# Routing by groups of tiles, the experts' output with tokens on partitions, and one block for the fold of the butterflies and the second combination

### Which function is being tuned?

```python
def _L0_ffn_ref(x, gate_w, gate_b, w1, b1, w2, b2):
    ...
    C = int(math.ceil(T * K / E * CF))
    logits = xt @ gate_w + gate_b
    probs = jax.nn.softmax(logits, axis=-1)
    top_w, top_i = jax.lax.top_k(probs, K)
    w = top_w / jnp.sum(top_w, axis=-1, keepdims=True)
    flat_e = top_i.reshape(-1)
    oh = jax.nn.one_hot(flat_e, E, dtype=jnp.int32)
    pos_all = jnp.cumsum(oh, axis=0) - 1
    pos = jnp.take_along_axis(pos_all, flat_e[:, None], axis=1)[:, 0]
    valid = pos < C
    ...
    xe = jnp.zeros((E, C, D), x.dtype).at[flat_e, pos_d].add(x_rep, mode='drop')
    he = jax.nn.gelu(jnp.einsum('ecd,edf->ecf', xe, w1) + b1[:, None, :], approximate=False)
    ye = jnp.einsum('ecf,efd->ecd', he, w2) + b2[:, None, :]
    y_flat = ye[flat_e, jnp.minimum(pos, C - 1)] * valid[:, None].astype(x.dtype)
    y = (y_flat.reshape(T, K, D) * w[..., None]).sum(axis=1)
...
x = x + 0.5 * _L0_ffn_ref(_layernorm(x), ...)      # mixture of experts
x = x + _L0_attn_ref(_layernorm(x), ...)           # linear attention
x = x + 0.5 * _L0_ffn_ref(_layernorm(x), ...)      # mixture of experts
x = x + 0.5 * _L1_ffn_ref(_layernorm(x), ...)      # butterfly FFN
x = x + _L1_attn_ref(_layernorm(x), ...)           # window attention
x = x + 0.5 * _L1_ffn_ref(_layernorm(x), ...)      # butterfly FFN
```

### What was edited?

The routing runs over eight groups of four tiles. Each engine goes through the groups in turns with a lag for each step: moments of the layer norm, normalising, picking, placing, scattering. The count of earlier picks is kept as a running sum in `before` and added by a second matmul. The scatters read the normalised tiles, of which there are four groups of buffers; the blocks for the layer norm's statistics go.

In the experts the hidden values are the stationary operand of the second product, in three tiles of 128, 128 and 64 rows, and `w2` moves with 256 columns; the transposes back and the copies `yT` go, and VectorE adds the bias from PSUM, tile by tile.

The second combination moves into the block of the fold, with eight buffers for gathered tiles, and VectorE alternates between the two. The first combination stays as it was.

```diff
+        before = ph.sb("before", [P, NT + 1, E])
...
+            for g in range(G if first else 0):
+                sp.dma_start(x_res[:, tiles_of(g), :], x_in[:, g * GW:(g + 1) * GW, :].rearrange(
+                    "a (t p) d -> p (a t) d", p=P)).then_inc(group_loaded[g], 16)
+                if g == 0:
+                    sp.dma_start(gw[:], gate_w.rearrange("(k p) e -> p k e", p=P)).then_inc(gate_loaded, 16)
+                    sp.dma_start(gb[:], gate_b.partition_broadcast(P)).then_inc(gate_loaded, 16)
...
+        def in_turn(steps):
+            last = max(lag for lag, _ in steps)
+            for i in range(G + last):
+                for lag, step in steps:
+                    if 0 <= i - lag < G:
+                        step(i - lag)
...
+            def norm_moments_of(g):
+                ts = tiles_of(g)
+                if first:
+                    dve.wait_ge(group_loaded[g], 16)
+                    for j in range(GT):
+                        token_stats(nc, stats, x_res, GT * g + j).then_inc(stats_done, 1)
+                    dve.wait_ge(stats_done, GT * (g + 1))
...
+            def normalise(g):
+                dve.wait_ge(rstd_ready, g + 1)
+                if g >= SOURCES:
+                    dve.wait_ge(scattered[g % SOURCES], sw_landed(g // SOURCES - 1, 2 * GT))
                 for j in range(GT):
                     t = GT * g + j
...
+            def pick(g):
...
+                link(nc.vector.tensor_tensor(logits[:], pL[p][:], spread(gb[:], 1, GT), ALU.add))
+                for k, src in ((0, logits), (1, work2)):
+                    link(nc.vector.reduce_max(best[p][:, k, :], src[:], AX.X))
+                    link(nc.vector.tensor_tensor(equal[:], src[:], spread(best[p][:, k, :], 2, E), ALU.is_equal))
+                    link(nc.vector.tensor_tensor(work[:], equal[:], rev, ALU.mult))
...
+                for j in range(GT):
+                    t = GT * g + j
+                    ins = nc.vector.tensor_tensor(before[:, t + 1, :], before[:, t, :], picked[p][:, j, :], ALU.add)
+                    if j < GT - 1:
+                        link(ins)
...
+            def put(g):
...
+                order(nc.vector.tensor_tensor(here[:], hot[p][:], spread(pC[p][:], 1, 2), ALU.mult))
+                order(nc.vector.reduce_sum(place[:], here[:], AX.X))
...
+                nc.vector.tensor_tensor(scatter_row[:, ts, :].rearrange("p t k -> p k t"), row[:],
+                                        cst["dump"][:, :, ts], ALU.add).then_inc(rows_ready, 1)
...
+            in_turn([(0, norm_moments_of), (1, normalise), (2, pick), (3, put)])
...
+            def counts(g):
+                pe.wait_ge(picked_ready, g + 1)
+                if g >= 2:
+                    pe.wait_ge(rows_ready, g - 1)
+                nc.tensor.matmul(pC[g % 2][:].rearrange("p t e -> p (t e)"), cst["lower"][:],
+                                 picked[g % 2][:].rearrange("p t e -> p (t e)"), start=True, stop=False)
+                nc.tensor.matmul(pC[g % 2][:].rearrange("p t e -> p (t e)"), cst["ones"][:],
+                                 before[:, GT * g:GT * (g + 1), :].rearrange("p t e -> p (t e)"), start=False, stop=True
+                                 ).then_inc(counts_in_psum, 1)
+            in_turn([(1, transposes), (2, counts), (1, logits_of)])
...
+            def power(g):
+                pool.wait_ge(moments, 7 * (g + 1))
+                nc.gpsimd.tensor_tensor(rstd[:, tiles_of(g)], var[:, tiles_of(g)], cst["neg_half"][:, tiles_of(g)],
+                                        ALU.pow).then_inc(rstd_ready, 1)
+            def scatter(g):
+                if g == 0 and first:
+                    pool.wait_ge(zeroed, 16 * ZEROINGS)
+                pool.wait_ge(rows_ready, g + 1)
+                for j in range(GT):
                     for k in range(2):
                         pool.indirect_dma_start(
+                            out=xe, out_offset=bass.IndirectOffsetOnAxis(ap=scatter_row[:, GT * g + j, k:k + 1], axis=0),
+                            in_=xn[g % SOURCES][:, j, :], in_offset=None).then_inc(scattered[g % SOURCES], 16)
+            in_turn([(0, power), (4, scatter)])
+            for r in range(SOURCES):
+                pool.wait_ge(scattered[r], sw_landed(G // SOURCES - 1, 2 * GT))
...
+    HC = math.ceil(C / 32) * 32
+    stationary = [(at_row, math.ceil(n / 32) * 32) for at_row, n in tiles]
...
-            pe.wait_ge(y_ready, after(NJ * (e - 1) - 1))
...
-            def transpose_back(e, last_of_all=False):
-                pe.wait_ge(yT_ready, after(DK * e + DK - 1))
-                pe.wait_ge(x_split, after(e if last_of_all else e + 1))
-                for j, (at_row, n) in enumerate(tiles):
-                    for m in range(DK):
-                        last = nc.tensor.transpose(y_rows[0:n, j * D + m * P:j * D + (m + 1) * P],
-                                                   yT[:, m, at_row:at_row + n], ident[:])
-                last.then_inc(yr_in_psum, 1)
...
-                for m in range(DK):
-                    pe.wait_ge(yT_ready, after(DK * (e - 1) + m))
-                    cols = slice(m * P, (m + 1) * P)
+                for j, (at_row, n) in enumerate(stationary):
+                    pe.wait_ge(y_ready, after(NJ * e + max(j - 2, -1)))
+                    rows = slice(at_row, at_row + n)
                     for f in range(FK):
-                        if m == 0:
+                        if j == 0:
                             pe.wait_ge(h_split, after(FK * e + f))
-                        last = split_matmul(nc, pY[:, m, 0:C], (w2h[p][:, f, cols], w2l[p][:, f, cols]),
-                                            (hTh[p][:, f, :], hTl[p][:, f, :]), f == 0, f == FK - 1)
+                        last = split_matmul(nc, pY[0:n, j % 2, 0:D], (hTh[p][:, f, rows], hTl[p][:, f, rows]),
+                                            (w2h[p][:, f, :], w2l[p][:, f, :]), f == 0, f == FK - 1)
                     last.then_inc(y_in_psum, 1)
...
-                for m in range(DK):
-                    act.wait_ge(y_in_psum, after(DK * e + m))
-                    act.wait_ge(yr_in_psum, after(e - 1))
-                    nc.scalar.activation(yT[:, m, :], pY[:, m, 0:C], ACT.Copy).then_inc(yT_ready, 1)
...
+            def take_y(i, p, j):
                 e = 2 * i + p
+                if j == 0:
+                    dve.wait_ge(b2_loaded[p], landed(i))
+                    if not (isinstance(i, int) and i == 0):
+                        dve.wait_ge(stored[p], sw_landed(i - 1, 2))
+                dve.wait_ge(y_in_psum, after(NJ * e + j))
+                n = tiles[j][1]
+                nc.vector.tensor_tensor(yo[p][0:n, j, :], pY[0:n, j % 2, 0:D], b2s[p][0:n, :],
+                                        ALU.add).then_inc(y_ready, 1)
             def expert(i, p, last_of_all=False):
                 e = 2 * i + p
                 for f in range(FK):
                     dve.wait_ge(h_ready, after(FK * e + f))
                     if f == 0:
+                        dve.wait_ge(y_in_psum, after(NJ * (e - 1) - 1))
+                    split(hTh[p][:, f, 0:C], hTl[p][:, f, 0:C], h[:, f % NR, :], CUTS * e + 2 + f, h_split)
+                    if f == 0 and not (isinstance(e, int) and e == 0):
+                        take_y(i - 1 + p, 1 - p, 2)
                 if not last_of_all:
                     split_w1(e + 1, 1 - p)
                     split_x(e + 1, 1 - p)
+                take_y(i, p, 0)
+                if not last_of_all:
                     cut_w2(e + 1, 1 - p)
+                take_y(i, p, 1)
...
-def fold_butterflies(nc, tag, cst, w_exp, b_exp, up_w, up_b, down_w, w_con, b_con, down_b, folded):
+def fold_and_combine(nc, tag, cst, w_exp, b_exp, up_w, up_b, down_w, w_con, b_con, down_b, folded,
+                     T, x_res, ye, gather_row, weight, stats):
...
+        got = [ph.sb(f"got{r}", [P, 2, D]) for r in range(RING)]
+        gathered, added = ph.pool_dma_sems("gathered", RING), ph.sem("added")
...
+            def combine(first, last):
+                for t in range(first, last):
+                    dve.wait_ge(gathered[t % RING], sw_landed(t // RING, 2))
+                    for k in range(2):
+                        if k:
+                            dve.wait_ge(added, 2 * t + 1)
+                        nc.vector.scalar_tensor_tensor(
+                            out=x_res[:, t:t + 1, :], in0=got[t % RING][:, k:k + 1, :], scalar=weight[:, t, k:k + 1],
+                            in1=x_res[:, t:t + 1, :], op0=ALU.mult, op1=ALU.add).then_inc(added, 1)
+                    dve.wait_ge(added, 2 * t + 2)
+                    token_stats(nc, stats, x_res, t)
+            combine(0, 6)
+            mix_stage(0)
+            low_stages(0)
+            mix_stage(1)
+            combine(6, 10)
+            mix_stage(2)
+            combine(10, 13)
+            low_stages(1)
+            combine(13, 17)
+            mix_stage(3)
```

(156 more changed lines are left out.)

130 lines of the change are left out of this document (76 added, 54 removed).

### Where does the old version spend its time?

How to read it: one execution, slowest core, us unless ns; L and a number is a source line. 1 busy time by engine, 2 the same in 40 slices (tenths; PEclk the granted TensorE clock), 3 DMA queues, 4 the chain that set the end, 5 groups by cost and what they waited for, 6 DMA issues and landing times. The chain is left out here.

```text
span 3895.9 us, 61403 instructions
## 1 busy us (share of the span) xinstructions
PE 2832.5 (73%) x20431; PEld 2043.1 (52%) x20431; DVE 2735.7 (70%) x4443; ACT 1723.8 (44%) x1827; POOL 1826.7 (47%) x1040
## 2 busy tenths in 40 slices
PE   4069999807999506999970698767787787787399
PEld 4068898705666406988970498212232232232298
DVE  3368888746766336888874465668888888898565
ACT  1023333301111002333320322789999999999122
POOL 0533333360000053333336100899999999999000
PEclk7579999958988558999995599989899999899799
DMA  3245555320000024554533100003122112112300
GB/s 147 71 158 169 167 170 171 121 86 15 1 0 1 1 77 161 170 169 166 175 111 108 33 4 3 25 6 66 28 50 66 34 44 66 36 41 66 88 17 27
DMA packets 241183, 303.56 MB, mean 78 GB/s; under 512 B 99012, under 2 KB 203752, under 8 KB 234984
## 3 DMA queue, kind: packets, MB, share of 16 engines
q1 hardware_dynamic: 214972, 246.06, 21.4%
q0 software_dynamic: 19456, 53.77, 4.1%
q10 hardware_dynamic: 6576, 1.37, 0.2%
HBM read 224.57 MB, written 72.37 MB: 76 GB/s over the span
## 5 line engine op out<-in xcount | busy, mean ns | idle before, releaser
L2079 POOL TENSOR_TENSOR window_pair<-window_feat 128x1056 f32<-128x1056 f32 x512 | 1118.0, 2232 | 44.9 <-PE window_pW L1946 32.5
L2034 ACT ACTIVATE window_pair<-window_pair,tables_offset 128x2048 f32<-128x2048 f32 x512 | 996.6, 1998 | 41.2 <-POOL window_pair L2079 21.8
L1946 PE MATMUL window_pW<-window_pair,tables_reduce 128*32 128x512 f32 x4096 | 566.3, 635 | 194.7 <-ACT window_pair L2034 177.6
L2139 DVE TENSOR_TENSOR window_pair<-window_feat,window_pB 128x992 f32<-128x992 f32 x512 | 599.6, 1180 | 60.3 <-PE window_pW L1946 59.3
L73 POOL TENSOR_TENSOR moe_experts_w2l<-moe_experts_w2s,moe_experts_w2h 128x2048 fp32r<-128x2048 f32 x64 | 294.1, 4595 | 451.5 <-DVE moe_experts_w2h L68 451.5
L68 DVE CAST moe_experts_hTh<-moe_experts_h 128x308 fp32r<-128x308 f32 x512 | 310.8, 607 | 140.4 <-ACT moe_experts_h L629 140.4
L629 ACT ACTIVATE moe_experts_h<-moe_experts_pH,moe_experts_b1T 128x308 f32<-128x308 f32 x512 | 258.8, 518 | 202.1 <-PE moe_experts_pH L82 164.2
L80 PE MATMUL moe_experts_pH<-moe_experts_xTh,moe_experts_w1h 128*128 128x308 f32 x1024 | 318.0, 311 | 13.8 <-DVE moe_experts_xTl L73 13.8
L80 PE MATMUL moe_experts_pY<-moe_experts_hTh,moe_experts_w2h 128*128 128x308 f32 x1024 | 326.7, 319 | 1.9 <-DVE moe_experts_hTl L73 1.6
L81 PE MATMUL moe_experts_pY<-moe_experts_hTl,moe_experts_w2h 128*128 128x308 f32 x1024 | 319.3, 312 | 0.0
L82 PE MATMUL moe_experts_pY<-moe_experts_hTh,moe_experts_w2l 128*128 128x308 f32 x1024 | 318.5, 311 | 0.0
(11 more groups left out here) (302 smaller groups left out, 6000.4 us busy)
## 6 DMA issues: line engine op xcount, KB each, us to landing
moe_experts_w1s<-in_L_ffn_w_dram SPq DMA_DIRECT2D x64, 1024.0 KB, 4.8
moe_experts_w2s<-in_L_ffn_w_dram SPq DMA_DIRECT2D x64, 1024.0 KB, 5.4
window_wide<-window_band SPq DMA_DIRECT2D x64, 512.0 KB, 5.9
moe_experts_xr<-xe SPq DMA_DIRECT2D x64, 256.0 KB
ye<-moe_experts_yo POOLq DMA_DIRECT2D x64, 256.0 KB, 4.0
window_band<-window_prob SPq DMA_DIRECT2D x32, 512.0 KB, 5.0
xe<-moe_route_zeros SPq DMA_DIRECT2D x9, 1024.0 KB, 11.6
moe_experts_b2s<-in_L_ffn_b_dram SPq DMA_DIRECT2D x64, 128.0 KB, 3.7
```

The lines of the kernel that those rows point to most:

```text
L1946: last = nc.tensor.matmul(pW[q * FT:(q + 1) * FT, b, :], wt["reduce"][:, k].rearrange("p two h k -> p (two h k)"), pair[st % RING][:, q, : ...
L2034: nc.scalar.activation(pair[st % RING][:], pair[st % RING][:], ACT.Gelu, bias=wt["offset"][:, st:st + 1]).then_inc(s["gelu_ready"], 1)
L2079: nc.gpsimd.tensor_tensor(pair[st % RING][:, :, DVE_TOKENS:GW], feat[p][:, :, st + 1 + DVE_TOKENS:st + 1 + GW], feat[p][:, :, W + DVE_TOKE ...
L2139: nc.vector.tensor_tensor(pair[st % RING][:, :, 0:DVE_TOKENS].rearrange("p (b q) t -> p b q t", q=HALF), feat[p][:, :, st + 1:st + 1 + DVE ...
```

### What were the times without the change?

| what | us |
|---|---|
| median of 3 runs (lowest, highest) | 3902.91 (3901.59, 3913.98) |
| time of the profiled execution | 3897.51 |
| its span in the trace | 3895.9 |
| TensorE busy (matmul) | 2832.5 (73%) |
| VectorE busy | 2735.7 (70%) |
| GpSimd busy | 1826.7 (47%) |
| ScalarE busy | 1723.8 (44%) |

### Did it help?

The kernel now needs 5.9% less time.

The changed kernel takes 3676.96 us (median of four runs, 3668.13 to 3678.22) against 3904.31 us for the kernel before beside it (3901.59 to 3913.98): a ratio of 0.941, interval [0.9387, 0.9431]. The profiled execution took 3678.22 us, its span is 3676.6.

A forecast was written before the change was run, and what follows sets the result against it. The prediction took serial chains, not an engine at its peak, to bound the kernel where the change acts. 3903 less 104 us for the routings and 65 us for fold and combination gave 3734; predicted 3735 us, range 3685 to 3790.

The forecast's parts named there:

- Routing: 104 us forecast: Both routings: scatters start under the picking of later groups; 54 us saved in the first, 50 us in the second.
- 13 us for each of the eight groups: Routing: GpSimd's scatters 10.2 us, a small power and a landing wait per group; VectorE 11 to 12 us.
- 50 us, by analogy: Second routing: the same chain as the first without the zeroing, 50 us saved.
- the routing's sum: First routing: first scatter near 50 us, plus 8 x 13, last ends near 154 us instead of 208: 54 us saved.
- Fold and second combination: 65 us forecast: Second combination and fold, 171 us one after the other, become one block of 105 us: 65 us saved.
- VectorE's sum: Joint block of second combination and fold: VectorE's work holds both, estimated at 105 us.
- Experts: 0, give or take 25 us, forecast: Experts, paced by TensorE: output change counted as zero, give or take 0.4 us x 64 = 25 us.
- the forecast's balance: Per expert: 1.9 us more matmul and some 0.5 us waiting, against 0.82 us transposes and 1.57 us bias wait gone.
- The way to slower: Experts' output: weight loads not hidden under 256 columns, matmuls 0.2 us apart, 5 us more per expert, near 4065 us; slower 0.03.

### Why was the prediction right in direction and too small in size?

The main cause of the measured 227 us is overlap around GpSimd's indirect DMAs: 115.0 us come from issuing the routing's scatters while later groups are still being picked (with the scatters held back until all groups were picked, the kernel took 3797.72 us instead of 3676.96), and 77 us from doing the fold's loads, factors and mixing while the combination's gathers are issued (31.6 of them shown by a run that undid the mixing's part; the other 45 stayed in that run, and that they are the hidden loads and factors is read from the traces). The forecast named these two as the gains and the experts' output as neutral, which is the right order. By the stages of the traces its sum is 37.3 us short in the routing, 12.0 in the fold and 8.4 in the experts.

**Routing: 104 us forecast, 141.3 measured.** The forecast took 13 us for each of the eight groups of four tiles, putting the scatters' issue, a small power and the landing of earlier scatters one after the other. Measured is 11.0 us in the mean: (131.9 - 44.0) / 8. The starts of the eight groups' scatters are 11.4, 13.7, 11.6, 10.2, 10.9, 10.3 and 10.1 us apart. Eight scatters at 1.27 us are 10.2 us, and the five later groups take little more; a power of about 1.1 us stands behind the first three only, since GpSimd is through with the first five powers before its first scatter. VectorE's turn of a group is 10.3 us without its waits, where 11 to 12 was forecast, and runs beside it. The failed step is putting a landing, and a power, in series in every group. The row buffer is wanted again four groups later. VectorE does wait for landings there, 3.5 us in the first routing and 6.6 in the second, but GpSimd mostly has picked rows left to scatter; only the 13.7 us, with 2.4 us of waiting for VectorE, and the 10.9, with 1.05, show it. One such wait, the timeline of VectorE in the second routing:

```profile
1248.31 0.16 DVE L357 SCALAR_TENSOR_TENSOR moe_route_var<-moe_route_mdif,moe_route_m 128x4 f32<-128x4 f32 x1
1251.08 1.46 DVE L366 TENSOR_SCALAR moe_route_xn<-all_x_res,all_mean,all_rstd 128x256 f32<-128x256 f32 x4 [2.61 <-DMA xe<-moe_route_xn,moe_route_scatter_row]
```

With twice as many row buffers these waits are gone, the 13.7 us become 11.7, and the first routing is 2.6 us shorter, the second 1.4. The period accounts for 8 x 2 = 16 us in the first routing, and the start was also 6 us earlier there (44.0 us, where 50 was forecast). The forecast gave the second routing 50 us, by analogy, where it gained 67.0; its scatters took 86.2 us, where eight groups at 13 us would be 104.

**Not named in the routing's sum: the lighter chain.** With the overlap undone the two routings still kept 26.3 us of their gain, 15.0 and 11.3. It comes in through the start of the first scatter. In the trace of the kernel before, a block that made means and powers of all 32 tiles stood ahead of the second routing for some 11 us; in the changed kernel this is done per group, inside the routing. That this block is the second routing's share is read from the trace, not tried by itself, and the first routing's share stays open.

**Fold and second combination: 65 us forecast, 77.0 measured.** The forecast held the joint block to VectorE's sum, estimated at 105 us. It takes 93.0 us, with VectorE busy for 71.6 of them. The failed step is the engine that sets the end, and with it the size: VectorE's sum is smaller, and GpSimd needs 88.2 us from the start of its first gather to the end of its last, 64 gathers at 1.32 us and 3.5 us of bias operations in between. The last gather ends at 1984.60 us, and VectorE adds its rows at 1986.44. GpSimd's timeline in the changed kernel, first and last gather:

```profile
1896.36 1.05 POOL L968 DMA_INDIRECT fold_got<-ye,all_gather_row  x1 [10.25 <-POOLq L111]
...
1983.65 0.95 POOL L968 DMA_INDIRECT fold_got<-ye,all_gather_row  x1 [0.30 <-issue]
```

Leaving 32 small statistics operations of VectorE out of this block, 0.43 us each, did not move its end (96.2 against 96.0 us from the first gather to the layer norm). With the combination done first and the mixing after it the block took 31.6 us more, so VectorE sets the end only where its work is left to stand behind the gathers. The other 45 us show in VectorE's waits. In the kernel before, from the combination to the layer norm (waiting engine and tile, releaser, total us, times, longest):

```profile
DVE all_x_res L783 <- DMA moe_combine_got<-ye,moe_combine_row: 45.9, 32, 16.5
DVE fold_blocku L895 <- PE fold_pY L950: 17.8, 1, 17.8
DVE fold_blockd L895 <- PE fold_pX L950: 15.6, 1, 15.6
```

With the combination first in the joint block VectorE no longer waits for the fold's first factors from TensorE (33.4 us before), since the loads and factors come while the rows are added, and it waits 11.4 us less for rows; together 44.8 us:

```profile
DVE all_x_res L935 <- DMA fold_got<-ye,all_gather_row: 34.5, 30, 4.8
```

In the changed kernel the mixing fills the waits for rows further, and one wait for a factor comes back:

```profile
DVE all_x_res L935 <- DMA fold_got<-ye,all_gather_row: 13.6, 9, 4.7
...
DVE fold_blocku L916 <- PE fold_pY L1008: 3.9, 1, 3.9
```

**Experts: 0, give or take 25 us, forecast; 8.4 measured.** Both sides of the forecast's balance were there, and both came out smaller. TensorE's busy time rose by 24.9 us in the first stage of 32 experts, 0.78 us per expert (1.9 us more matmul less 0.82 us of transposes would be 1.1), and its idle time fell by 28.9 us, from 54.5 to 25.6, 0.90 us per expert (1.57 us less 0.5 would be 1.07). The net is 0.13 us per expert where zero was forecast, well within what was allowed. The idle time lay largely in waits for the bias addition: up to 1.6 us per expert before (TensorE was idle for 23.5 of 300 us of the stage, all of it there), 0.6 at most after. With the old form of the output put back alone, each stage of experts took 4.4 us more.

The forecast also did not see that VectorE's cast of the hidden units, 308 columns, gets shorter. It took 607 ns in the mean before. After:

```profile
L68 DVE CAST moe_experts_hTh<-moe_experts_h 128x308 fp32r<-128x308 f32 x512 | 199.4, 390 | 243.0 <-ACT moe_experts_h L639 243.0
```

The median of these casts is 0.31 us, but one that meets GpSimd's split of the second weight into high and low parts is held up. The timelines of GpSimd and then VectorE in the kernel before show a cast that starts 1.2 us into that operation, takes 3.57 us and ends 0.17 us after it:

```profile
482.07 4.60 POOL L73 TENSOR_TENSOR moe_experts_w2l<-moe_experts_w2s,moe_experts_w2h 128x2048 fp32r<-128x2048 f32 x1 [6.43 <-DVE moe_experts_w2h L68]
```

```profile
483.27 3.57 DVE L68 CAST moe_experts_hTh<-moe_experts_h 128x308 fp32r<-128x308 f32 x1 [1.29 <-ACT moe_experts_h L629]
```

In the changed kernel the split stands elsewhere in the turn, and the cast that meets it starts late in it: 1.35 us instead of 3.57. With the old output put back the mean cast took 617 ns. How much of the 4.4 us per stage this is, if any, and how much the shorter wait for the bias addition, was not separated.

The Trainium skill, "SBUF — State Buffer", section "Who interferes with whom", says that VectorE in its two-port modes, which a cast can enter, and GpSimd share a port pair as an exclusive lock: who issues first has it for the whole instruction, and the other is blocked. The trace agrees: the cast ends at 483.27 + 3.57 = 486.84 us, GpSimd's operation at 482.07 + 4.60 = 486.67.

**The way to slower did not come.** The matmuls of 256 columns go 0.118 us apart, although a 128x128 weight load is recorded at 0.19 us for each: the loads stay hidden.

### What carries over to other kernels?

Indirect DMAs issued from GpSimd are a serial engine stage of their own: count them at their issue time, start the first as early as its data allows, and put the work of other engines under them. In a pipeline price the period by the busiest engine's own turn, count a small operation only in the groups where it falls, and put a landing in series only where the buffer it frees is wanted at once. Sum the engines of a merged block one by one before naming the one that sets its end; here the one with less busy time in the profile (68.7 against 71.6 us) set it, because 0.30 us between two issues is not counted as busy.

### What did the runs show of the hardware?

A scatter of 128 rows holds GpSimd for 0.97 us in the mean, and the next follows 0.30 us later. The gathers of the joint block hold it for 1.03 us in the mean (0.95 to 2.07), and for 0.97 us where the mixing was moved behind them; what lengthens them beside the mixing was not tried. From the end of a group's last issue (1249.53 us) to the use of its buffer (1251.08) it is about 1.5 us, from that issue's start (1248.56) 2.5. The Trainium skill, "DMA: Bandwidth & Descriptors", section "Anatomy of one DMA — SWDGE (gpsimd) path", puts the fixed cost of a DMA at about 2.0 us, most of it the receipt of the write at its target, and calls the generation of descriptors "small, variable". The 2.0 us lie between the two numbers here; the issue of an indirect DMA is not small beside them, as its 1.27 to 1.32 us set the pace of two stages.

The granted clock of TensorE was 1.00 of full speed (2.4 GHz) in the first routing and 0.50 (1.2 GHz) in the second, both 54 us busy by the record. The groups' mean period was 11.0 us at the full clock and 10.8 at half of it, so the lower clock did not lengthen it where GpSimd's issue sets the pace.
